# Two adaLN layers: the second layer's attention with another order of units, other batches, and key sums folded on GpSimd

**Profile.** How to read it: one execution, slowest core, us unless ns; L and a number is a source line. 1 busy time by engine, 2 the same in 40 slices (tenths; PEclk the granted TensorE clock), 3 DMA queues, 4 the chain that set the end, 5 groups by cost and what they waited for, 6 DMA issues and landing times. The chain is left out here.

```text
span 3253.7 us, 92585 instructions
## 1 busy us (share of the span) xinstructions
PE 2822.5 (87%) x37874; PEld 2483.9 (76%) x37874; DVE 2396.6 (74%) x5212; ACT 1458.7 (45%) x3128; POOL 785.0 (24%) x888
## 2 busy tenths in 40 slices
PE   4777777389999999999999999999999985888876
PEld 2444544289999999999999999999999985778622
DVE  4999999577677677767767767776776644777499
ACT  2554544234443544444444445445434533555354
POOL 2444444101111112111111111211111111222176
PEclk7989889699999999999999999999999998999899
DMA  1000000300000000000000000000000002111133
GB/s 57 25 27 28 24 27 27 75 3 7 7 12 7 7 12 8 7 7 12 7 7 12 8 7 9 11 7 7 12 8 7 9 6 90 39 39 39 37 100 89
DMA packets 104352, 75.38 MB, mean 23 GB/s; under 512 B 8384, under 2 KB 101312, under 8 KB 103872
## 3 DMA queue, kind: packets, MB, share of 16 engines
q1 hardware_dynamic: 104000, 70.19, 7.5%
HBM read 48.21 MB, written 21.95 MB: 22 GB/s over the span
## 5 line engine op out<-in xcount | busy, mean ns | idle before, releaser
L1246 DVE TENSOR_TENSOR l_v<-l_ring,l_ks 64x512 f32<-64x512 f32 x1024 | 706.0, 689 | 452.8 <-PE l_ring L1108 439.0
L1028 ACT ACTIVATE l_qa<-l_ring 64x512 f32<-64x512 f32 x1024 | 638.2, 623 | 617.6 <-PE l_ring L1108 608.5
L1106 PE MATMUL l_ring<-l_hT_hi,l_w_hi 128*128 128x256 f32 x3072 | 897.1, 292 | 16.2 <-DVE l_qa L1260 8.4
L1108 PE MATMUL l_ring<-l_hT_hi,l_w_lo 128*128 128x256 f32 x3072 | 860.1, 280 | 0.3 <-issue 0.3
L1107 PE MATMUL l_ring<-l_hT_lo,l_w_hi 128*128 128x256 f32 x3072 | 860.1, 280 | 0.0
L1106 PEld LDWEIGHTS l_ring<-l_hT_hi,l_w_hi 128*128 128x128 f32 x3072 | 578.3, 188 | 54.8 <-DVE l_qa L1260 19.8
L998 POOL TENSOR_TENSOR l_qa<-l_qa,l_rden 128x384 f32<-128x384 f32 (+1 forms) x320 | 279.4, 885 | 1324.4 <-DVE l_rden L1258 936.5
L1108 PEld LDWEIGHTS l_ring<-l_hT_hi,l_w_lo 128*128 128x128 f32 x3072 | 579.5, 189 | 0.5 <-issue 0.5
L1107 PEld LDWEIGHTS l_ring<-l_hT_lo,l_w_hi 128*128 128x128 f32 x3072 | 579.8, 189 | 0.0
L1151 PE MATMUL l_o_ps<-l_qa,l_wo 64*128 64x128 f32 x8192 | 492.9, 272 | 1.9 <-DVE l_qa L1260 1.9
L1151 PEld LDWEIGHTS l_o_ps<-l_qa,l_wo 64*128 64x128 f32 x8192 | 469.0, 186 | 18.5 <-issue 2.0
(11 more groups left out here) (214 smaller groups left out, 3477.8 us busy)
## 6 DMA issues: line engine op xcount, KB each, us to landing
l_staged<-L_wqkv SPq DMA_DIRECT2D x32, 192.0 KB, 2.3
l_x<-x SPq DMA_DIRECT2D x64, 64.0 KB
x<-l_y SPq DMA_DIRECT2D x64, 64.0 KB
l_h<-x SPq DMA_DIRECT2D x64, 64.0 KB
l_xres<-x SPq DMA_DIRECT2D x64, 64.0 KB
l_wo<-L_wo SPq DMA_DIRECT2D x2, 2048.0 KB, 17.4
x<-l_xres SPq DMA_DIRECT2D x64, 64.0 KB
fa_x<-x SPq DMA_DIRECT2D x64, 64.0 KB
```

Source lines behind the costliest of these rows:

```text
L1028: last = act.activation(qa[half(ab), :, heads_of(u, par), :].rearrange("p t c s -> p c t s"), ps, ACT.Relu, scale=SCALE)
L1106: pe.matmul(ps[:, c], w_hi[:, cols], hi, start=True, stop=False)
L1108: last = pe.matmul(ps[:, c], w_lo[:, cols], hi, start=False, stop=True)
L1246: last = dve.tensor_tensor(v[half(ab), :, heads_of(u, par), :].rearrange("p t c s -> p c t s"), ps, scale, ALU.mult)
```

**Timings so far.**

| what | value |
|---|---|
| time, median of 3 runs | 3254.18 us (3253.0 to 3256.1) |
| the profiled execution's own time, and its span | 3256.56 us, span 3253.7 us |
| TensorE busy / VectorE busy / ScalarE busy / GpSimd busy, whole span | 2822.5 / 2396.6 / 1458.7 / 785.0 us |
| 800 to 2750 us: TensorE / VectorE / ScalarE / GpSimd busy | 1855.11 / 1359.84 / 878.24 / 320.14 us of 1950 |
| granted TensorE clock there, three thirds | 1.00, 1.00, 0.97 |
| start of the value units of two successive rounds on VectorE | 1613.64 and 1676.34 us |

**Task.**

```python
h = _layernorm(x, axis=-1) * (1 + ca) + sa
x = x + ga * _L1_attn_ref(h, L1_attn_Wq, L1_attn_Wk, L1_attn_Wv, L1_attn_Wo, L1_attn_bo)

def _L1_attn_ref(x, Wq, Wk, Wv, Wo, bo):      # HEADS = DIM_HEAD = 64, SCALE = 1/8
    q, k, v = (x @ Wq), (x @ Wk), (x @ Wv)     # each reshaped to (b, s, 64, 64)
    q = jax.nn.relu(q) * SCALE
    k = jax.nn.relu(k)
    kv = jnp.einsum('bsid,bsjd->bsdj', k, v)
    out = jnp.einsum('bsid,bsdj->bsij', q, kv)
    q_norm = jnp.einsum('bsid,bsd->bsi', q, k.sum(axis=2))
    out = out / (q_norm[..., None] + EPS)
    return out.reshape(b, s, h * h) @ Wo + bo
```

**Change tried.** The batches are sized 7 x 6, 6 x 2 and 5 x 2 (before 7 x 4 and 6 x 6), and stand in groups of three, three and four instead of five groups of two. Key units 6 and 7 follow the last query unit, units 4 and 5 stand around query unit 5, and two each stand between the groups of batches. The key sums and the turned tokens leave the ring for free columns of `o_ps`. GpSimd does the two adds that fold `ksum`. ScalarE adds the epsilon to both halves of the denominators in one instruction. The turning back of the output and the residual stand behind query unit 5, not behind value units 6 and 7. The rest of the diff is the bookkeeping of counts.

```diff
@@ layer1_attention @@
-    BATCHES = [7] * 4 + [6] * 6
+    BATCHES = [7] * 6 + [6] * 2 + [5] * 2
+    GROUPS = (range(0, 3), range(3, 6), range(6, 10))
...
     def places(g):
-        loop = not isinstance(g, int)
-        if not loop and g < 0:
+        if g < 0:
             seq = [("turn", 0), ("turn", 1)] + [("k0", u) for u in range(UNITS)] + [("ks", 0)]
             seq += [("v", u) for u in range(UNITS)]
             for u in range(UNITS):
                 seq += [("q", u), ("k", u)]
             return seq + [("turn", 2)]
-        seq, keys = [], 0
-        for k in range(0, NB, 2):
-            seq += [("att", k), ("att", k + 1)]
-            if k == 0 and (loop or g < LAST):
-                seq.append(("ks", 0))
-            if loop or g + 2 <= LAST:
-                upto = min(k + 2, UNITS - 1)
-                seq += [("k", u) for u in range(keys, upto)]
-                keys = upto
-        if loop or g < LAST:
-            seq += [("v", 0), ("v", 1), ("v", 2), ("v", 3), ("q", 0), ("q", 1), ("v", 4), ("q", 2), ("q", 3), ("v", 5), ("q", 4),
-                    ("q", 5), ("v", 6), ("q", 6), ("v", 7), ("q", 7)]
-            if loop or g + 2 <= LAST:
-                seq.append(("k", UNITS - 1))
-            if loop or g + 3 <= LAST:
+
+        def keys(*units):
+            return [("k", u) for u in units] if g + 2 <= LAST else []
+
+        seq = [("att", k) for k in GROUPS[0]]
+        if g < LAST:
+            seq.append(("ks", 0))
+        seq += keys(0, 1) + [("att", k) for k in GROUPS[1]] + keys(2, 3) + [("att", k) for k in GROUPS[2]]
+        if g < LAST:
+            seq += [("v", 0), ("v", 1), ("v", 2), ("v", 3), ("q", 0), ("q", 1), ("v", 4), ("q", 2), ("q", 3), ("v", 5), ("q", 4)]
+            seq += keys(4) + [("q", 5)] + keys(5) + [("v", 6), ("q", 6), ("v", 7), ("q", 7)] + keys(6, 7)
+            if g + 3 <= LAST:
                 seq.append(("turn", 2))
...
+    RINGED = ("att", "k0", "v", "q", "k")
+    RING_ORDER = [(g, n) for g in range(-1, PAIRS) for n, (w, _) in enumerate(places(g)) if w in RINGED]
+    RING_PLACE = {place: i for i, place in enumerate(RING_ORDER)}
...
-            return ring[:, (first_place(g) + n) % 3]
+            return ring[:, RING_PLACE[g, n] % 3]
...
-        def turned(g, n):
-
-            return buffer(g, n)[:, 0, 0:TOK].rearrange("p (s t a) -> p s t a", s=2, a=2)
+        ks_ps, turn_ps = o_ps[:, 0, TOK:2 * TOK], o_ps[:, 1, TOK:2 * TOK]
+
+        def turned():
+
+            return turn_ps.rearrange("p (s t a) -> p s t a", s=2, a=2)
...
+                def fold_keys(g, w, had):
+
+                    wait_evacuated(pool, "dve", g, at(g, w, UNITS - 1))
+                    steps.start(had)
+                    steps.wait(steps.mark(pool.tensor_tensor(ksum[:, 0:2, :], ksum[:, 0:2, :], ksum[:, 2:4, :], ALU.add)))
+                    ksum_done.mark(pool.tensor_tensor(ksum[:, 0, :], ksum[:, 0, :], ksum[:, 1, :], ALU.add))
+
                 def body(g, odd):
                     scale_att(g)
                     residual(g)
                     if has(g, 3):
-                        root(g + 3)
-
-                for n in range(3):
-                    root(n)
+                        root(g + 3, 2 * g + 5)
+                    if has(g, 2):
+                        fold_keys(g, "k", 2 * g + 5 + has(g, 3))
+
+                root(0, 0)
+                root(1, 1)
+                fold_keys(-1, "k0", 2)
+                root(2, 3)
+                fold_keys(-1, "k", 4)
...
-                    ps = products(g, n, m)[:, 1]
-                    den_b_done.mark(act.activation(rden[:, k, 1, 0:m], ps[:, :, DH], ACT.Identity, bias=eps_att[:, 0:1]))
-                    evac["act"].mark(act.copy(qa[:, t0:t0 + m, :, 1], ps[:, :, 0:DH]))
+                    ps = products(g, n, m)
+                    den_done.mark(act.activation(rden[:, k, :, 0:m], ps[:, :, :, DH], ACT.Identity, bias=eps_att[:, 0:1]))
+                    evac["act"].mark(act.copy(qa[:, t0:t0 + m, :, 1], ps[:, 1, :, 0:DH]))
...
-                        last = act.copy(ks[half(ab), :], buffer(g, n)[half(ab), 0, P * ab:P * ab + P])
+                        last = act.copy(ks[half(ab), :], ks_ps[half(ab), P * ab:P * ab + P])
...
-                    if n < 3:
-                        if isinstance(g, int) and g < 0:
-                            return
-                        g = g - 1
-                        n += len(places(g))
-                    n -= 3
+                    place = RING_PLACE[g, n]
+                    if place < 3:
+                        return
+                    g, n = RING_ORDER[place - 3]
                     for by in evac:
                         if places(g)[n][0] in BY[by]:
                             wait_evacuated(pe, by, g, n)
                 def key_sums(g, n):
                     ksum_done.wait(pe, g + 2)
-                    acquire(g, n)
-                    unit_done.mark(pe.matmul(buffer(g, n)[:, 0, 0:TOK], fold_sb[:, :], ksum[:, 0, :], start=True, stop=True))
+                    if g >= 0:
+                        wait_evacuated(pe, "act", g - 1, at(g - 1, "ks", 0))
+                        gated_done.wait(pe, g)
+                    unit_done.mark(pe.matmul(ks_ps, fold_sb[:, :], ksum[:, 0, :], start=True, stop=True))
                 def turn(g, n, u):
                     h_done.wait(pe, (u if u < 2 else g + 3) + 1)
-                    acquire(g, n)
+                    if g >= 0:
+                        wait_evacuated(pe, "dve", g - 1, at(g - 1, "turn", 2))
+                        gated_done.wait(pe, g + 1)
+                    elif u > 0:
+                        wait_evacuated(pe, "dve", g, at(g, "turn", u - 1))
                     for t in range(2):
-                        last = pe.transpose(buffer(g, n)[:, 0, t * P:t * P + P], h[:, t, :], ident_sb[:, :])
+                        last = pe.transpose(turn_ps[:, t * P:t * P + P], h[:, t, :], ident_sb[:, :])
                     unit_done.mark(last)
...
-                            if (w, u) == ("v", 6):
+                            if (w, u) == ("q", 5):
                                 turn_back(g)
...
-                    if u == UNITS - 1:
-                        wait_evacuated(dve, "dve", g, n)
-                        step(dve.tensor_tensor(ksum[:, 0:2, :], ksum[:, 0:2, :], ksum[:, 2:4, :], ALU.add))
-                        ksum_done.mark(dve.tensor_tensor(ksum[:, 0, :], ksum[:, 0, :], ksum[:, 1, :], ALU.add))
...
-                    step(dve.tensor_scalar(rden[:, k, 0, 0:m], ps[:, :, DH], EPS_ATT, None, ALU.add))
-                    den_b_done.wait(dve, g * NB + k + 1)
+                    den_done.wait(dve, g * NB + k + 1)
                     rden_done.mark(dve.reciprocal(rden[:, k, :, 0:m], rden[:, k, :, 0:m]))
...
-                    after = None if isinstance(g, int) and g < 0 else ("v", 7) if has(g, 1) else places(g)[-1]
+                    after = None if isinstance(g, int) and g < 0 else ("q", 5) if has(g, 1) else places(g)[-1]
```

More of the change, by code:

```diff
@@ L806, in places @@
             return seq + [("turn", 2)]
-        seq, keys = [], 0
-        for k in range(0, NB, 2):
-            seq += [("att", k), ("att", k + 1)]
-            if k == 0 and (loop or g < LAST):
-                seq.append(("ks", 0))
-            if loop or g + 2 <= LAST:
-                upto = min(k + 2, UNITS - 1)
-                seq += [("k", u) for u in range(keys, upto)]
-                keys = upto
-        if loop or g < LAST:
-            seq += [("v", 0), ("v", 1), ("v", 2), ("v", 3), ("q", 0), ("q", 1), ("v", 4), ("q", 2), ("q", 3), ("v", 5), ("q", 4),
-                    ("q", 5), ("v", 6), ("q", 6), ("v", 7), ("q", 7)]
-            if loop or g + 2 <= LAST:
-                seq.append(("k", UNITS - 1))
-            if loop or g + 3 <= LAST:
+        def keys(*units):
[8 more added lines that the diff above has]
+            if g + 3 <= LAST:
                 seq.append(("turn", 2))
         return seq
-    ROUND = len(places(0))
-    assert ROUND == len(places(-1)) and ROUND % 3 == 0
     EVERY = ("att", "ks", "turn", "k0", "v", "q", "k")
@@ L834, in of @@
             return sum(w in BY[by] for w, _ in seq)
-        if not isinstance(g, int):
-            return g * of(places(0)) + of(places(-1)) + of(places(0)[:n + 1])
         return sum(of(places(r)) for r in range(-1, g)) + of(places(g)[:n + 1])
-    def first_place(g):
-        return 0 if not isinstance(g, int) or g < 0 else sum(len(places(r)) for r in range(-1, g))
+    RINGED = ("att", "k0", "v", "q", "k")
+    RING_ORDER = [(g, n) for g in range(-1, PAIRS) for n, (w, _) in enumerate(places(g)) if w in RINGED]
+    RING_PLACE = {place: i for i, place in enumerate(RING_ORDER)}
     with s.stack:
@@ L853, in layer1_attention @@
         ks = sb("l1_ks", [P, P])
-        rden = sb("l1_rden", [P, NB, 2, BATCHES[0]])
+        rden = sb("l1_rden", [P, NB, 2, max(BATCHES)])
         eps, power, eps_att = sb("l1_eps", [P, 2]), sb("l1_power", [P, 2]), sb("l1_eps_att", [P, 1])
```

(12 more changed lines are left out.)

**Predicted.** The prediction took TensorE to set the attention stage's time, with only waits and switches able to shrink. 1.5 + 0.4 - 0.6 = 1.3 us a round, times 31, is 40 us: 3254 - 40 = 3214 us, range 3192 to 3242 us.

**After the run.** The kernel now needs 0.86% less time.

The changed kernel takes 3228.09 us (3224.8 to 3230.14, 4 runs) against 3254.3 us (3253.0 to 3256.1, 4 runs): the ratio is 0.9914, with a 95% interval of 0.9901 to 0.9926, so 26 us are gone. Forecast were 40 us, in a range of 3192 to 3242 us. The profiled execution took 3229.77 us, span 3227.9 us.

What follows compares the result with a forecast made beforehand.

Steps and rivals of the forecast that it cites:

- The main cause: Attention round: two key units between last query and first token batch cover its wait of about 1.0 us for ScalarE's eviction.
- The other waits: Each round: key sums' 0.4 us wait for turned tokens is removed; the next key unit's 0.3 us wait probably shrinks.
- 1.5 us a round: Credit for TensorE's shorter waits: last query eviction about 1.0 us, key sums 0.4 us, next key unit 0.3 us.
- 0.2 and 0.3 us for new ones: Charges a round: last key unit waiting for last value unit's buffer, about 0.2 us; key sums hanging on GpSimd, 0.3 us.
- Fewer switches: Three batch groups instead of five save an estimated 0.4 us a round; entering costs 0.21 us instead of 0.12, leaving likewise.
- GpSimd's two adds: Folding the key sums, 512 and 256 elements: estimated 1.8 us, starting after the last key eviction, ending about with three batches.
- The 885 ns: GpSimd's time read for 384 elements a lane, from which the two adds were estimated at 1.8 us.
- the cost of long runs of batches: Four batches in a row, in the attention round, may cost 0.1 us a round.
- the net credit: Waits in a round: 1.5 us credited, less about 0.2 us for the value unit's buffer and 0.3 us for GpSimd's key sums.
- 31 rounds at 1.3 us: Attention stage: net gain of 1.3 us in each of the 31 rounds that have a successor, 40 us in all.

**Why the time fell, and by less than forecast.**

**The main cause was right.** The forecast was 3214 us. Before the change TensorE waited once a round, about 1 us, for ScalarE's eviction of the last queries before it could begin the token batches: 30.6 us between 800 and 2750 us. The prediction said that two key units behind the last query, instead of one, cover this. After the change one wait of 2.6 us is left. With the whole change in place except that a single key unit followed the last query, the kernel took 3258.25 us instead of 3228.09 us, and the wait was back with 31.3 us in 29 times. The covering key unit is what makes the change faster: 30 us hang on it, 25 us of them up to the end of the attention stage in the profiled executions (2680.24 against 2654.99 us).

**It pays only together with a lighter and less tied end of the round, which the prediction did not say.** In the kernel before, with that key unit moved and the batches still in pairs, the time was 3252.21 us against 3255.55 us. The wait for ScalarE was gone there too, but the key sums waited 17.1 us for the turned tokens to leave the ring (11.9 us before), the first batch 10.0 us for a key eviction, and the second batch started 0.3 us late in every round: VectorE had one more eviction to do just where it also had the residual, the folds and the turned tokens. The change takes the residual forward and the sums and turned tokens out of the ring. Of the lighter end, the folds are not what counts: with them back on VectorE the changed kernel took 3224.32 us, not distinguishable from GpSimd's. Whether the earlier residual or the freed ring does the rest was not separated.

**The other waits and the switches were near.** For all waits together the prediction credited 1.5 us a round and charged 0.2 and 0.3 us for new ones, 1.0 us net. The waits fell by 28.0 + 3.5 + 7.1 = 38.6 us over the some 30 rounds between 800 and 2750 us, 1.3 us a round: the first batch's wait from 30.6 to 2.6 us, the key sums' from 11.9 to 8.4 us (7.4 + 1.0), the next key unit's from 8.1 to 1.0 us. The 8.4 us are the 0.3 us a round that was charged; of the 0.2 us that the last key unit was to wait for the last value unit's buffer, TensorE's waits list nothing there. Fewer switches were to save 0.4 us a round, and the projection units with their switches take 0.4 us less (the table below). GpSimd's two adds were estimated at 1.8 us and took 1.30 + 0.73 = 2.03 us. The 885 ns that the estimate started from is not the time of 384 elements alone, as the prediction read it, but the mean of scalings of 384 and of 448 elements (842 and 950 ns).

**The step that failed is the cost of long runs of batches.** The prediction gave 0.1 us a round for four batches in a row and thought of buffers only. The fourth batch of the last group does wait for its buffer, some 0.2 us in 21 of 27 rounds, but the larger cost is another: TensorE's gaps without any releaser rose from 6.9 us to 27.0 us between 800 and 2750 us. That they belong to the length of a run is shown by three lengths. With the folds on VectorE, groups of three and four batches had 28.4 us of such gaps and took 3224.32 us, and groups of two had 7.4 us, all of it in the last rounds, where no key units part the groups, and took 3212.21 us. With the folds on GpSimd, groups of three and four had 27.0 us and took 3228.09 us, and groups of five had 65.3 us and took 3258.97 us.

Added up from start to start of TensorE's matmuls over 27 rounds, from the second to the 29th, a round is made of this (us):

| part of a round | before | after |
|---|---|---|
| waits with a named releaser | 1.66 | 0.35 |
| gaps without a releaser | 0.02 | 0.69 |
| within and between adjacent batches | 8.09 | 8.59 |
| projection units, with the switches to and from batches | 35.32 | 34.90 |
| key sums and turned tokens, with the steps into and out of them | 1.88 | 1.24 |
| output product, with the steps into and out of it | 15.93 | 15.93 |
| round | 62.89 | 61.70 |

Long runs thus cost 0.67 us in gaps and 0.50 us within the batches, some 1.2 us a round where 0.1 us was charged. That the 0.50 us go with the runs too is seen with the folds on VectorE: the batches take 8.61 us in groups of three and four and 8.15 us in groups of two. Of the 0.50 us, 0.2 us is the fourth batch's buffer; the rest is spread in small steps, and its cause is open. That a round still came out near the forecast, 1.19 us shorter where 1.3 us were forecast, is in part luck: the waits fell by 0.3 us more than the net credit, and the steps around the key sums and turned tokens, for which the prediction counted the waits alone, shrank by 0.63 us.

The gaps also keep step with TensorE's own program: from one such gap to a later one the trace counts 2785 + 2784 = 5569 matmuls and weight loads, in other intervals 1265 + 1264 = 2529 or 378 + 378 = 756. These are 22, 10 and 3 times about 253. The intervals in the changed kernel (window, length, busy us and, in brackets, count of matmuls, then of weight loads):

```profile
1162.38:1333.71 171.33, 168.77 (x2785) 162.68 (x2784) 119.05 (x195) 80.73 (x155) 28.90 (x37) 1.00 0.03 9
...
1457.25:1470.81 13.56, 12.62 (x378) 11.80 (x378) 10.45 (x18) 5.25 (x16) 7.19 (x9) 1.00 0.02 4
1641.40:1709.82 68.42, 66.73 (x1265) 64.23 (x1264) 48.42 (x80) 31.31 (x65) 16.47 (x21) 1.00 0.03 8
```

With the semaphore and register instructions of TensorE's sequencer counted in, the changed kernel's 29 gaps between 800 and 2520 us lie at multiples of 256 instructions from each other, to within one, and so do all 66 between 800 and 2750 us in the kernel with groups of five. The 256 instructions before each of the 29 hold 199 to 254 instructions of batches: the gaps opened where a whole step of the grid, or most of one, was issued in the batches' fast rhythm. Not every such step ends in a gap: of those with 250 or more instructions of batches before 2520 us, 19 of 31 did in the changed kernel and 53 of 56 with groups of five; with the batches in pairs there was no such step and no gap. In the kernel with groups of five, 254 instructions went out in about 2.2 us and the next came 3.55 us after the first of them. Two batches of seven tokens are 224 instructions and hold no whole step.

That the supply of instructions is what is late can be read from the DMA packets of the instruction queue (q8). The changed kernel's, between 800 and 2750 us (packets, MB, share), are 16,384 bytes each:

```profile
q8 instruction: 256, 4.19, 0.9%
```

Between the large gaps at 839.69 and 2632.26 us lie 245 such packets and 245 steps of 256 TensorE instructions, one for each. No step began sooner than 1.21 us after its packet had landed, and where TensorE stood idle it began 1.21 to 1.59 us after. With groups of five, 245 packets again go with 245 steps, and the least is 1.19 us. At one gap of the changed kernel the packet started at 1639.17 us and landed at 1640.11 us, TensorE had been idle since 1640.70 us and went on at 1641.41 us. Between 800 and 2650 us no two of these packets started less than 3.35 us apart, while the 36 steps with 250 or more instructions of batches were issued in 1.96 to 2.99 us from the first start to the last, at the median 2.04 us. Why a packet does not start earlier is not shown.

**The last part of the miss lies outside the regular rounds.** A round became 1.19 us shorter (62.89 to 61.70 us), and up to the 29th round's load 34.6 us were won (2475.92 against 2441.30 us). From that load to the feed-forward part the changed kernel took 213.69 us instead of 211.44 us, so that the attention stage ended 32.4 us earlier. The feed-forward part behind it, whose code the change does not touch, then took 572.9 us instead of 566.3 us at a granted clock of 0.89 instead of 0.91. Whether this is a price of the change is open: the same part took 563.86 us at 0.90 with the batches in pairs, and 569.1, 569.7 and 567.7 us in the other three kernels made from the changed one (folds on VectorE, one key unit behind the last query, groups of five), against 563.5 and 565.8 us in the two that only moved key units of the kernel before, with one profiled execution of each. The prediction's range held the time, but its 40 us assumed 31 rounds at 1.3 us and a constant rest.

**What to carry to other kernels.**

When an eviction is late for the unit that needs it, put independent work between them, but first read what the engine that must evict that work has to do at this place: the same move was worth 3 us alone and 30 us in the prepared kernel. Do not merge groups of small matmuls only to save switches: at about 17 ns for a matmul with its weight load (143 in 2.48 us), a run of more than some 250 instructions outran TensorE's instruction supply, one packet for 256 instructions in 3.22 us at the very best in these eight kernels, and breaking the runs with large matmuls was worth 12 us. A wait that the profile assigns to "issue", at distances that are multiples of one number of instructions, is the sign of it; the packets of the instruction queue then show whether the supply was late.

**What the runs showed of the hardware that I had not expected.**

TensorE's gaps without a releaser, 35 between 800 and 2750 us in the changed kernel and 66 with groups of five, lie at multiples of 256 of its instructions, about 253 of them matmuls and weight loads. With groups of five they are up to 2.1 us long, and the 127 matmuls and 127 weight loads between two of them went out in 2.22 us. One packet of 16,384 bytes of the instruction queue went with each block, 245 with 245, and TensorE began none of them sooner than 1.21 us after its packet had landed in the changed kernel and 1.19 us with groups of five. The output product is slower, 64 matmuls and 64 weight loads in 3.85 us, and TensorE's waits name no such gap in it. A releaser's name can be wrong by 0.1 us: a wait for ScalarE's query eviction, ended at 1400.61 us, was put down to a VectorE eviction that ended at 1400.73 us, while the waiting engine's next weight load had already started at 1400.72 us.
